# Attention outputs transposed in 32 by 32 blocks on VectorE instead of in 128 by 128 blocks on TensorE

## The chip, the core and the metric

One core of a Trainium2 chip runs the whole kernel. The metric is the device time of one execution in microseconds (us); lower is better.

## The reference, cut to what matters

One transformer block on `x` of shape (2, 2048, 256), all in float32: a modulated layer norm, causal attention with 16 query heads of width 16 that share 4 key and value heads (4 query heads to a group), an output projection, a gated residual, then a second modulated layer norm and a feed-forward part of width 1024.

```python
mod = (silu(c) @ wmod).reshape(2, 6, 1, -1)          # sa, ca, ga, sb, cb, gb; |ga|, |gb| kept >= 0.25
h = layernorm(x) * (1 + ca) + sa
q = (h @ wq.T).reshape(b, s, 4, 4, 16); k, v = (h @ wk.T), (h @ wv.T) as (b, s, 4, 16)
att = softmax(mask_causal(einsum('bsgmd,btgd->bgmst', q, k) / 4))
ctx = einsum('bgmst,btgd->bsgmd', att, v).reshape(b, s, 256)
x = x + ga * (ctx @ wo.T)
h = layernorm(x) * (1 + cb) + sb
x = x + gb * (relu(h @ W1 + b1) @ W2 + b2)
```

The change concerns the step from `att @ v` to `ctx @ wo.T`: the division by the softmax sums and the layout in which `ctx` reaches the projection.

## The kernel before, in words

**Tiling.** The tokens are cut in 8 chunks of 512, four per batch (`c` from 0 to 7; `local(c)` is its place in its batch). Each chunk has 4 rounds, one per group `g`. A round runs over the key tiles of 128 that the chunk may see: 4 in local chunk 0, 8, 12 and 16 in the later ones. One key tile of a round is a unit: four "scores" (one per head of the group, TensorE, bf16 parts), four exponentials (ScalarE, L902), four "values" products (TensorE, L1124) that add up in the PSUM bank `OUT_BANK`. The values weights hold a column of ones, so that each head's 32 PSUM partitions hold 16 outputs and the softmax sum, for 512 tokens in the free dimension.

**Beside the units.** Before a round can begin, its row maxima are needed: the "max" steps are 16 times (local chunk + 1) narrow score products whose maxima VectorE takes (L970 for full blocks, L975 with the causal mask). Three banks at a time are planned for them. Projections, the output projection and the feed-forward part of the neighbouring chunks are "fill" steps, put between the units. Column-tiled products ("narrow": four matmuls of 32 columns each, L1085, and values at L1124) use a quarter of the array each; fills such as q, kv, up and all transposes use the full array.

**What sets the order.** `make_plan` writes one list of steps; `fit` reorders four streams of it (scores, values, max steps, the rest) with a small model of the engines (`Model`), and each engine runs its own steps in that one order. So a step's place in the list is fixed when the program is built, and an engine that waits holds up everything behind it on that engine.

**The output path before.** When a round's values are complete, ScalarE copies `OUT_BANK` to `o_sb` (L917). Then, as the fill "oT", TensorE transposes `o_sb` in four 128 by 128 pieces into a shared PSUM bank (L1191). VectorE takes the reciprocal of the sums (L1058) and multiplies (L1060) into `ctx_tok`, with tokens on the partitions. After the fourth round, in the first round of the next chunk, the fill "ctxT" (two steps of four transposes, L1195) turns `ctx_tok` back, ScalarE copies each to `ctxT` (L951), and the fill "wo" multiplies by the gated output weights `wo_g` (narrow, L1085); VectorE adds it to the residual `xs` (L1074). The first values step of the next round waits for the copy `o_sb`.

**The end.** After the last round some "down" pieces of chunk 6 are kept back (`kept`, 8 of its 16) to keep TensorE busy: two between oT and ctxT, one between ctxT and wo, five while the second layer norm of chunk 7 is computed. Then follow hT, up and down of chunk 7.

Of the kernel before, what the change touches and what calls it, by code (L numbers as in the profile page):

```python
# [95 lines left out]
ROW_DMA, ROW_DMA_FIRST = 2300, 3500  # L96
STACK_DMA = 4500


# [42 lines left out]
class Model:  # L142
# [16 lines left out]
    def ready(self, step):  # L159
# [28 lines left out]
        if kind == "maxrows":  # L188
            return max(self.get("neg"), self.frees[-RING], min(self.free.values()))
        if kind == "ln2":  # L190
            return self.get("wo", step[1], step[2] // 2)
# [11 lines left out]
        if what in ("xT", "hT"):  # L203
            when.append(self.get("xn", "1" if what == "xT" else "2", c))
        elif what == "kv":
            when.append(self.get("h", "xT", c, DH - 1))
        elif what == "v":
            when.append(self.get("vT", c))
        elif what == "oT":
            when.append(self.get("o", GROUPS * c + n))  # L210
        elif what == "ctxT":
            when.append(self.get("oT", GROUPS * c + GROUPS - 1))
# [35 lines left out]
    def take(self, step):  # L248
# [28 lines left out]
        elif kind == "maxrows":  # L277
            self.frees.append(self.on_dve(P, self.on_pe(60, ready)))
            self.hold(step, self.frees[-1])
            self.done[("row", *step[1:])] = self.frees[-1] + (ROW_DMA if self.rows else ROW_DMA_FIRST)  # L280
            self.rows += 1
        elif kind in ("ln1", "ln2"):
            self.on_dve(D, max(ready, self.done.get(("x", step[1]), 0) if kind == "ln1" else 0))
# [14 lines left out]
        elif kind == "fill":  # L298
# [22 lines left out]
            elif what == "v":  # L321
                bank = self.done[("v", c)] = self.on_dve(CHUNK // 2, done)
            elif what == "oT":
                bank = self.done[("oT", GROUPS * c + n)] = self.on_dve(300, self.on_dve(110, done))
            elif what in ("ctxT", "up"):
                bank = self.done[("ctxT" if what == "ctxT" else "relu", c, n)] = self.on_act(1.1 * CHUNK, done)
            elif what in ("wo", "down"):
                bank = self.done[(what, c, n)] = self.on_dve(CHUNK, done)
# [29 lines left out]
def make_plan():  # L358
# [13 lines left out]
    def stats(kind, c):  # L372
        return [(kind, c, i) for i in range(CT)]
# [16 lines left out]
    for n, (c, g) in enumerate(rounds):  # L390
        begin, end = start[(c, g)], start[(c, g)] + tiles_of(c)
        pieces = []
        if n:

            pc, pg = rounds[n - 1]
            pieces += [("fill", "oT", pc, pg, 0)]
        if 0 < c < last:
# [7 lines left out]
        if c:  # L405
            before = c - 1
            if g == 0:
                pieces += fill("ctxT", before, DH) + fill("wo", before, CT // 2)
            elif g == 1:
# [6 lines left out]
            else:  # L416
                pieces += fill("down", before, CT // 2)[:2 * MT if c < last else MT]
                if before + CHUNKS <= last:
# [48 lines left out]

    kept = fill("down", last - 1, CT // 2)[MT:]
    steps = [("fill", "oT", *rounds[-1], 0)] + kept[:2] + fill("ctxT", last, DH) + kept[2:3] + fill("wo", last, CT // 2)
    steps += stats("ln2", last) + stats("xn2", last) + kept[3:] + fill("hT", last, DH)  # L470
    steps += fill("up", last, MT) + fill("down", last, CT // 2)
# [25 lines left out]
def adaln_block(nc, x, w_q, w_kv, w_o, w_up, b_up, w_down, b_down, cond, w_mod, out):  # L497
# [50 lines left out]
    vTs = tally(lambda s: ends(s) and s[1] == "kv")  # L548
    oTs = tally(lambda s: ends(s) and s[1] == "oT")
    biases = tally(lambda s: last_tile(s, "xn2"))  # L550
# [3 lines left out]
    with ExitStack() as ctx:  # L554
# [55 lines left out]
        o_sb = sb("o_sb", [P, CHUNK])  # L610
        inv_sum = sb("inv_sum", [P, CT, GH])
        ctx_tok = sb("ctx_tok", [P, CT, GROUPS, GH * HD])
        ctxT = sb("ctxT", [P, DH, CHUNK])
# [56 lines left out]
        s_apart = sem("waits_standing_alone")  # L670
        s_inv = sem("inv_sum_ready")

# [14 lines left out]

        def shape_oT(bank):

            return psum[:, bank, :].rearrange("p (i m v) -> p i m v", i=CT, m=GH)  # L690

# [186 lines left out]
        def _(act):  # L878
# [14 lines left out]
            for step in plan:  # L893
# [20 lines left out]
                elif round_ends(step):  # L914

                    act.wait_ge(s_pv, rounds.at(step))
                    nc.scalar.activation(o_sb[:], psum[:, OUT_BANK, :], ACT.Copy).then_inc(s_o, 1)  # L917
# [27 lines left out]
                elif what == "kv":  # L945
                    wait_filled(act, step)
                    nc.scalar.activation(vT[:], psum[0:P // 2, bank, :], ACT.Copy).then_inc(s_vT, 1)
                    split_high(step, DH)
                elif what == "ctxT":
                    wait_filled(act, step)  # L950
                    nc.scalar.activation(ctxT[:, n, :], src, ACT.Copy).then_inc(done, 1)  # L951
                elif what == "gate":
# [8 lines left out]
        def _(dve):  # L961
            for step in plan:
# [33 lines left out]
                elif kind in ("ln1", "ln2"):  # L996
# [6 lines left out]
                    if i == CT - 1:  # L1003
# [7 lines left out]
                        nc.vector.tensor_scalar(neg_mean[:], mv[:, :, 0], -1.0, None, ALU.mult).then_inc(s_ln, 1)  # L1011
                        nc.vector.tensor_scalar(var_eps[:], mv[:, :, 1], EPS, None, ALU.add).then_inc(s_var, 1)
                elif step == ("split", "qkv"):
                    for n, (parts, raw, _) in enumerate(split_weights("qkv")):
# [35 lines left out]
                elif what == "v":  # L1050
# [3 lines left out]
                                          .rearrange("p (t g d) -> p t g d", t=CT, g=GROUPS)).then_inc(done, 1)  # L1054
                elif what == "oT":
                    o = shape_oT(bank)
                    wait_filled(dve, step)
                    nc.vector.reciprocal(inv_sum[:], o[:, :, :, HD]).then_inc(s_inv, 1)  # L1058
                    dve.wait_ge(s_inv, oTs.at(step))
                    nc.vector.tensor_tensor(ctx_tok[:, :, n, :].rearrange("p i (m d) -> p i m d", m=GH),  # L1060
                                            o[:, :, :, 0:HD],
                                            inv_sum[:].unsqueeze(3).to_broadcast([P, CT, GH, HD]),
                                            ALU.mult).then_inc(done, 1)
                elif what in ("xT", "hT"):
# [14 lines left out]
        def _(pe):  # L1079
# [15 lines left out]
            for step in plan:  # L1095
# [87 lines left out]
                elif what == "v":  # L1183
                    wait_apart(pe, s_vT, vTs.at(fill_end("kv", c, 0)))
                    for i in range(CT):
                        last = nc.tensor.transpose(to[:, slices(i, GROUPS * HD)], vT[:, slices(i)],
                                      ident[0:GROUPS * HD, 0:GROUPS * HD])
                elif what == "oT":
                    pe.wait_ge(s_o, GROUPS * c + n + 1)
                    for i in range(CT):  # L1190
                        last = nc.tensor.transpose(to[:, slices(i)], o_sb[:, slices(i)], ident[:])  # L1191
                elif what == "ctxT":
# [60 lines left out]
```

## Time and profile before

| | |
|---|---|
| median of 3 runs | 1150.5 us (1148.92 to 1150.96) |
| the profiled execution, its own time | 1149.57 us |
| its span in the profile | 1147.9 us |
| TensorE busy | 95% of the span |
| VectorE busy | 73% |
| ScalarE busy | 67% |
| GpSimd busy | 17% |

How to read it: PE is TensorE's matmuls, PEld its weight loads, DVE is VectorE, ACT is ScalarE, POOL is GpSimd. The span is the time from the first to the last instruction. Matmuls are pipelined, so the duration of one matmul row is longer than the time after which the next one can start; the chain of work that ended last shows the steps from start to start. A float32 matmul of the program shows as two instructions in the profile.

### The profile page before, as it was taken

What the parts mean: (1) busy time and instruction counts of PE and PEld (TensorE: products, weight loads), DVE (VectorE), ACT (ScalarE), POOL (GpSimd) and SP (SyncE); (2) the same over time, 40 slices, a digit from 0 to 9 for tenths busy, and PEclk for the clock granted to TensorE, in tenths of its full rate; (3) what the DMA queues carried; (4) which work ended last, traced back from release to release, by engine and by line L of the source; (5) the groups of instructions that cost most, each with busy time, mean ns of one, the idle gap of its engine ahead of it and who ended that gap; (6) DMA issues with size and microseconds to landing.
All of it is one profiled execution on the core that took longest, in us unless ns stands there. A gap on an engine that the chain in (4) does not pass through costs nothing.

```text
span 1147.9 us, 38350 instructions
## 1 busy us (share of the span) xinstructions
PE 1085.5 (95%) x16320; PEld 586.5 (51%) x16320; DVE 836.5 (73%) x2250; ACT 766.0 (67%) x1583; POOL 193.6 (17%) x351
## 2 busy tenths in 40 slices
PE   6588999999999999999989989999999999999978
PEld 5343555554555454544555645574555554454445
DVE  3789877978779898872667777798877988887020
ACT  5356775578764778777774577547876477877941
POOL 4342211112010112100241051111211001110020
PEclk9799999999999999999999999999999999999999
DMA  9600040104000004000122204000400000000000
GB/s 273 96 4 2 22 51 2 40 3 71 2 3 11 31 3 67 6 2 3 40 43 30 90 10 63 3 21 3 65 8 3 11 13 3 2 3 2 3 20 19
DMA packets 32379, 32.79 MB, mean 29 GB/s; under 512 B 4560, under 2 KB 31440, under 8 KB 32208
## 3 DMA queue, kind: packets, MB, share of 16 engines
q1 hardware_dynamic: 31664, 29.81, 13.4%
q8 instruction: 129, 2.11, 0.8%
q10 hardware_dynamic: 544, 0.53, 0.1%
q14 instruction: 42, 0.34, 0.1%
HBM read 10.10 MB, written 4.19 MB: 12 GB/s over the span
## 4 chain that ended last, share of the span: by engine, by line
PE 78%; ACT 11%; DVE 3%; issue 2%; POOL 1%; POOLq 0%; DVEq 0%; ACTq 0%
PE psum L1085 46%; PE psum L1124 19%; ACT probs L902 7%; PE psum L1091 4%; PE psum L1092 3%; PE psum L1093 3%; ACT xn L910 1%; DVE row_max L970 1%; PE psum L1191 1%; ACT hT L939 1%; PE psum L1173 1%; ACT h_part L942 1%; ACT o_sb L917 1%; DVE scratch L975 1%; PE psum L1195 1%
## 5 line engine op out<-in xcount | busy, mean ns | idle before, releaser
L902 ACT ACTIVATE probs<-psum 128x512 f32<-128x512 f32 (+3 forms) x1280 | 597.9, 540 | 258.2 <-PE psum L1085 254.7
L970 DVE TENSOR_REDUCE row_max<-psum 128x1 f32<-128x512 f32 x768 | 500.2, 684 | 71.7 <-PE psum L1085 68.7
L1085 PE MATMUL psum<-k_stack,q_stack 96*32 96x512 bf16 (+3 forms) x5120 | 403.5, 351 | 6.1 <-DVE rest L1048 2.1
L1085 PE MATMUL psum<-q_stack,k_stack 98*32 98x512 bf16 (+3 forms) x5120 | 390.6, 349 | 10.5 <-issue 5.5
L1124 PE MATMUL psum<-probs,values 128*32 128x512 f32 (+3 forms) x2560 | 295.8, 532 | 13.8 <-POOL probs L872 6.0
L975 DVE CUSTOM_DVE_ANT_0 scratch<-psum,causal 128x128 bf16<-128x128 f32 (+3 forms) x512 | 241.8, 483 | 63.0 <-issue 48.4
L1085 PEld LDWEIGHTS psum<-k_stack,q_stack 96*32 96x32 bf16 x5120 | 146.9, 96 | 191.2 <-issue 54.9
L872 POOL TENSOR_SCALAR_AFFINE_SELECT probs<-probs 128x256 f32<-128x256 f32 x256 | 103.3, 408 | 761.5 <-ACT probs L902 759.6
L1085 PEld LDWEIGHTS psum<-q_stack,k_stack 98*32 98x32 bf16 x5120 | 147.4, 96 | 161.1 <-issue 36.8
L1085 PE MATMUL psum<-wdown_g,relu 128*32 128x256 f32 x2048 | 131.8, 379 | 0.0
L1124 PEld LDWEIGHTS psum<-probs,values 128*32 128x32 f32 x2560 | 77.6, 110 | 65.4 <-ACT o_sb L917 13.5
L1085 PEld LDWEIGHTS psum<-wdown_g,relu 128*32 128x32 f32 x2048 | 69.5, 110 | 37.9 <-issue 3.0
L957 ACT ACTIVATE relu<-psum,bup 128x512 f32<-128x512 f32 x64 | 44.0, 687 | 58.4 <-PE psum L1093 58.4
L1074 DVE TENSOR_TENSOR xs<-psum,xs 128x512 f32<-128x512 f32 x32 | 22.1, 690 | 66.6 <-PE psum L1085 66.5
L1091 PE MATMUL psum<-h_part,wup 128*128 128x512 f32 x128 | 55.0, 430 | 4.1 <-issue 1.9
L1067 DVE TENSOR_TENSOR h_part<-hT,h_part 128x512 fp32r<-128x512 f32 x32 | 22.1, 692 | 44.8 <-ACT h_part L942 44.8
L1092 PE MATMUL psum<-h_part,wup 128*128 128x512 f32 x128 | 51.4, 402 | 0.0
L1093 PE MATMUL psum<-h_part,wup 128*128 128x512 f32 x128 | 51.2, 400 | 0.0
L975 DVE DVE_READ_ACCUMULATOR2_ANT row_max<- 128x1 f32 x512 | 42.0, 82 | 0.0
L910 ACT ACTIVATE xn<-xs,shift,rstd 128x256 f32<-128x256 f32 x64 | 34.1, 602 | 9.8 <-POOL shift L828 9.7
L864 POOL TENSOR_TENSOR part<-rest,part 128x512 bf16<-128x512 f32 x24 | 27.7, 1161 | 58.6 <-ACT part L927 58.5
L1091 PEld LDWEIGHTS psum<-h_part,wup 128*128 128x128 f32 x128 | 24.5, 192 | 17.7 <-ACT probs L902 4.9
(88 smaller groups left out, 596.8 us busy)
## 6 DMA issues: line engine op xcount, KB each, us to landing
q_stack<-part SPq DMA_DIRECT2D x96, 128.0 KB, 4.7
xs<-x SPq DMA_DIRECT2D x8, 512.0 KB, 3.8
out<-xs SPq DMA_DIRECT2D x16, 256.0 KB, 2.1
k_stack<-part SPq DMA_DIRECT2D x48, 64.0 KB, 3.3
wdown_g<-w_down SPq DMA_DIRECT2D x2, 1024.0 KB, 9.9
relu<-w_mod SPq DMA_DIRECT2D x1, 1024.0 KB, 7.8
probs<-w_up SPq DMA_DIRECT2D x1, 1024.0 KB, 10.4
relu<-w_mod ACTq DMA_DIRECT2D x1, 512.0 KB, 5.6
```

The lines of the kernel that those rows point to most:

```text
L864: nc.gpsimd.tensor_tensor(part[2][:, n, :], rest[:, n, :], part[1][:, n, :], ALU.subtract).then_inc(s_lo, 1)
L872: nc.gpsimd.affine_select(out=p, in_=p, compare_op=ALU.is_ge, fill=0.0, base=0, pattern=[[0, 2], [1, P]], channel_multiplier=-1).then_inc( ...
L902: nc.scalar.activation(probs[:, u % PROBS, h, first:], psum[:, bank_of[step], first:], ACT.Exp, scale=SCALE).then_inc(s_exp, 1)
L910: last = nc.scalar.activation(xn[:, i, :], xs[:, c % CHUNKS, i, :], ACT.Identity, scale=rstd[:, i:i + 1], bias=shift[:, i:i + 1])
L957: nc.scalar.activation(relu[:, n, :], src, ACT.Relu, bias=bup[:, n:n + 1]).then_inc(done, 1)
L970: nc.vector.tensor_reduce(to, psum[:, bank, :], AX_X, ALU.max).then_inc(s_max_free, 1)
L975: nc.vector.tensor_tensor_reduce(scratch[:, n % RING, 0:wide], psum[:, bank, 0:wide], causal[:, CHUNK - wide:], 1.0, NEG, ALU.add, ALU.max ...
L1085: last = nc.tensor.matmul(to[slices(t, VW)], w[:, slices(t, VW)], moving, start=start, stop=stop, skip_group_check=True)
L1091: nc.tensor.matmul(to, w[0], h[0], start=start, stop=False)
L1092: nc.tensor.matmul(to, w[1], h[0], start=False, stop=False)
L1093: return nc.tensor.matmul(to, w[0], h[1], start=False, stop=stop)
L1124: last = nc.tensor.matmul(psum[slices(m, VW), OUT_BANK, first:], values[:, key_tile(c, j), g, :], probs[:, u % PROBS, m, first:], start=(j ...
```

## The change

The fills oT and ctxT go. In their place VectorE has one step "turn" per round, on the same `o_sb`: it transposes all 32 by 32 blocks of `o_sb` at once (128 by 512), takes the reciprocal of the 16 sums per partition, multiplies into `ctx_tok`, and in every second round transposes `ctx_tok` in 32 by 32 blocks straight into `ctxT`. `ctx_tok` now holds two groups only. Since the blocks stay in their 32 partitions, the rows of `ctxT` come in another order, and the rows of `w_o` are put in that order on the host. ScalarE's copy into `o_sb` waits for the turn of the round before; the projection waits for the turns of rounds 1 and 3. At the end ten "down" pieces are kept back instead of eight: five behind the turn, ahead of wo, and five, as before, while the layer norm is computed.

```diff
+KEPT = 10
@@ Model.take
+        elif kind == "turn":
+            _, c, g = step
+            self.done[("oT", GROUPS * c + g)] = self.on_dve(CHUNK, ready)
+            self.on_dve(CHUNK // 2, self.dve + DVE_LATENCY)
+            if g % DH:
+                self.done[("ctxT", c, g // DH)] = self.on_dve(CHUNK, self.dve + DVE_LATENCY)
@@ make_plan
-            pieces += [("fill", "oT", pc, pg, 0)]
+            pieces += [("turn", pc, pg)]
...
-                pieces += fill("ctxT", before, DH) + fill("wo", before, CT // 2)
+                pieces += fill("wo", before, CT // 2)
...
-                pieces += fill("down", before, CT // 2)[:2 * MT if c < last else MT]
+                pieces += fill("down", before, CT // 2)[:2 * MT if c < last else 2 * MT - KEPT]
...
-    kept = fill("down", last - 1, CT // 2)[MT:]
-    steps = [("fill", "oT", *rounds[-1], 0)] + kept[:2] + fill("ctxT", last, DH) + kept[2:3] + fill("wo", last, CT // 2)
-    steps += stats("ln2", last) + stats("xn2", last) + kept[3:] + fill("hT", last, DH)
+    kept = fill("down", last - 1, CT // 2)[-KEPT:]
+    steps = [("turn", *rounds[-1])] + kept[:KEPT // 2] + fill("wo", last, CT // 2)
+    steps += stats("ln2", last) + stats("xn2", last) + kept[KEPT // 2:] + fill("hT", last, DH)
@@ buffers
-        inv_sum = sb("inv_sum", [P, CT, GH])
-        ctx_tok = sb("ctx_tok", [P, CT, GROUPS, GH * HD])
+        inv_sum = sb("inv_sum", [P, CHUNK // VW])
+        o_tok = sb("o_tok", [P, CHUNK // VW, VW])
+        ctx_tok = sb("ctx_tok", [P, CHUNK // VW, DH, HD])
@@ scalar
+                    if (c, g) != (0, 0):
+                        act.wait_ge(s_turn, turn_at(*before_round(c, g), 1))
                     act.wait_ge(s_pv, rounds.at(step))
                     nc.scalar.activation(o_sb[:], psum[:, OUT_BANK, :], ACT.Copy).then_inc(s_o, 1)
...
-                elif what == "ctxT":
-                    wait_filled(act, step)
-                    nc.scalar.activation(ctxT[:, n, :], src, ACT.Copy).then_inc(done, 1)
@@ vector
+                elif kind == "turn":
+                    _, c, g = step
+                    wait_past(dve, s_turn, turn_at(c, g, 0))
+                    dve.wait_ge(s_o, GROUPS * c + g + 1)
+                    nc.vector.transpose(o_tok[:].rearrange("p b v -> p (b v)"), o_sb[:]).then_inc(s_turn, 1)
+                    dve.wait_ge(s_turn, turn_at(c, g, 1))
+                    nc.vector.reciprocal(inv_sum[:], o_tok[:, :, HD]).then_inc(s_turn, 1)
+                    dve.wait_ge(s_turn, turn_at(c, g, 2))
+                    nc.vector.tensor_tensor(ctx_tok[:, :, g % DH, :], o_tok[:, :, 0:HD],
+                                            inv_sum[:].unsqueeze(2).to_broadcast([P, CHUNK // VW, HD]),
+                                            ALU.mult).then_inc(s_turn, 1)
+                    if g % DH:
+                        if c:
+                            wait_filled(dve, fill_end("wo", c - 1, CT // 2 - 1))
+                        dve.wait_ge(s_turn, turn_at(c, g, 3))
+                        nc.vector.transpose(ctxT[:, g // DH, :],
+                                            ctx_tok[:].rearrange("p b s d -> p (b s d)")).then_inc(s_turn, 1)
...
-                elif what == "oT":
-                    o = shape_oT(bank)
-                    wait_filled(dve, step)
-                    nc.vector.reciprocal(inv_sum[:], o[:, :, :, HD]).then_inc(s_inv, 1)
-                    dve.wait_ge(s_inv, oTs.at(step))
-                    nc.vector.tensor_tensor(ctx_tok[:, :, n, :].rearrange("p i (m d) -> p i m d", m=GH),
-                                            o[:, :, :, 0:HD],
-                                            inv_sum[:].unsqueeze(3).to_broadcast([P, CT, GH, HD]),
-                                            ALU.mult).then_inc(done, 1)
@@ tensor
-                elif what == "oT":
-                    pe.wait_ge(s_o, GROUPS * c + n + 1)
-                    for i in range(CT):
-                        last = nc.tensor.transpose(to[:, slices(i)], o_sb[:, slices(i)], ident[:])
-                elif what == "ctxT":
-                    wait_drained(pe, "oT", c, GROUPS - 1)
-                    for i in range(CT):
-                        last = nc.tensor.transpose(to[:, slices(i)], ctx_tok[:, i].rearrange("p g d -> p (g d)")[:, slices(n)],
-                                      ident[:])
...
                         if n == 0 and piece == 0:
-                            wait_drained(pe, "ctxT", c, k)
+                            pe.wait_ge(s_turn, turn_at(c, DH * k + 1, 4))
@@ kernel
+    w_o = np.asarray(L0_attn_wo).T.reshape(DH, DH, GH, HD, D).transpose(0, 2, 1, 3, 4).reshape(D, D)
```

## Rows read from the trace of the kernel before

**Rows 1.** The page, part 1: busy time of each engine.

```profile
PE 1085.5 (95%) x16320; PEld 586.5 (51%) x16320; DVE 836.5 (73%) x2250; ACT 766.0 (67%) x1583; POOL 193.6 (17%) x351
```

**Rows 2.** Busy time by stretch: 0:50 start, then chunks 0 to 7, then the end.

```profile
core 0: us, PE busy (x) PEld busy (x) DVE busy (x) ACT busy (x) POOL busy (x), PEclk, DMA share, GB/s
...
50.00:101.00 51.00, 41.23 (x712) 20.09 (x712) 41.60 (x155) 26.47 (x68) 19.53 (x38) 0.90 0.06 8
101.00:224.00 123.00, 120.19 (x1858) 65.66 (x1862) 101.69 (x284) 79.74 (x168) 21.41 (x40) 1.00 0.14 23
224.00:382.00 158.00, 155.81 (x2410) 82.70 (x2406) 130.88 (x322) 111.54 (x231) 21.30 (x40) 1.00 0.11 22
...
568.00:650.00 82.00, 75.79 (x1170) 46.67 (x1166) 59.18 (x205) 45.43 (x103) 20.52 (x39) 1.00 0.24 39
```

**Rows 3.** The page, part 4: the chain that ended last, by engine.

```profile
PE 78%; ACT 11%; DVE 3%; issue 2%; POOL 1%; POOLq 0%; DVEq 0%; ACTq 0%
```

**Rows 4.** Groups by line: the instructions of the output path (columns as in part 5).

```profile
L1191 PE MATMUL psum<-ident,o_sb 128*128 128x128 f32 x128 | 20.8, 285 | 1.4 <-ACT o_sb L917 1.0 <-DVE row_max L970 0.2
...
L1060 DVE TENSOR_TENSOR ctx_tok<-psum,inv_sum 128x256 f32<-128x256 f32 x32 | 13.6, 424 | 1.1
...
L1195 PE MATMUL psum<-ident,ctx_tok 128*128 128x128 f32 x64 | 9.7, 281 | 1.1 <-ACT hT L939 0.9 <-ACT probs L902 0.2
L951 ACT ACTIVATE ctxT<-psum 128x512 f32<-128x512 f32 x16 | 9.0, 598 | 3.3 <-PE psum L1195 3.3
L1058 DVE RECIPROCAL inv_sum<-psum 128x16 f32<-128x16 f32 x32 | 8.0, 250 | 18.1 <-PE psum L1191 18.1
```

**Rows 5.** The chain in order of time, 1050:1148 (start us, us, what).

```profile
1049.87 0.43 PE psum L1085 x8
...
1066.50 0.65 PE psum L1085 x12
1067.15 0.59 PE psum L1191 x4
1067.74 0.55 PE psum L1085 x8
1068.28 0.86 PE psum L1124 x8
...
1101.80 1.02 PE psum L1195 x8
```

**Rows 6.** Groups by line: other VectorE instructions, as neighbours for the new ones.

```profile
L1067 DVE TENSOR_TENSOR h_part<-hT,h_part 128x512 fp32r<-128x512 f32 x32 | 22.1, 692 | 44.8 <-ACT h_part L942 44.8
...
L982 DVE TENSOR_REDUCE neg_max<-row_max 128x16 f32<-128x16 f32 (+3 forms) x32 | 6.3, 196 | 0.9
...
L1030 DVE SCALAR_TENSOR_TENSOR gate<-relu 128x1024 f32<-128x1024 f32 x1 | 1.2, 1225 | 0.0
...
L1017 DVE TENSOR_TENSOR wkv<-probs,wkv 128x256 fp32r<-128x256 f32 x1 | 0.4, 425 | 0.8 <-ACT wkv L922 0.8
```

**Rows 7.** Chunk 0, 76:98: busy time as in group 2.

```profile
76.00:98.00 22.00, 18.00 (x298) 8.01 (x298) 20.90 (x65) 10.45 (x27) 9.75 (x17) 1.00 0.01 3
```

**Rows 8.** The chain in 76:98, by line.

```profile
by line: DVE row_max L970 44.7%; issue 16.0%; DVE scratch L975 12.7%; PE psum L1085 9.9%; DVE neg_parts L985 6.1%; DVE row_max L975 4.8%; PE psum L1124 3.5%; POOL probs L872 1.9%; DVE neg_max L982 1.8%; DVE neg_parts L987 0.6%
```

**Rows 9.** Waits, whole span (engine line waited for: us, times, longest).

```profile
ACT probs L902 <- PE psum L1085: 254.7, 327, 13.6
...
PEld psum L1085 <- ACT probs L902: 65.0, 218, 0.8
...
PEld psum L1085 <- DVE row_max L970: 42.1, 136, 1.3
```

**Rows 10.** The end in order of time, 1090:1148 (start, us, instruction, idle before it).

```profile
1097.36 1.14 PE L1124 MATMUL psum<-probs,values 128*32 128x256 f32 x16 [0.92 <-ACT probs L902]
...
1098.56 0.60 ACT L917 ACTIVATE o_sb<-psum 128x512 f32<-128x512 f32 x1 [1.24 <-PE psum L1124]
...
1099.30 0.63 PE L1191 MATMUL psum<-ident,o_sb 128*128 128x128 f32 x4 [0.80 <-ACT o_sb L917]
...
1103.63 3.64 PE L1085 MATMUL psum<-wo_g,ctxT 128*32 128x256 f32 x64
...
1106.87 4.23 PEld L1085 LDWEIGHTS psum<-wdown_g,relu 128*32 128x32 f32 x80
1107.09 4.50 PE L1085 MATMUL psum<-wdown_g,relu 128*32 128x256 f32 x80
```

**Rows 11.** The chain in 50:1148, by line.

```profile
by line: PE psum L1085 48.4%; PE psum L1124 19.5%; ACT probs L902 7.3%; PE psum L1091 4.1%; PE psum L1092 3.4%; PE psum L1093 3.4%; issue 1.7%; ACT xn L910 1.5%; DVE row_max L970 1.4%; PE psum L1191 1.2%; ACT hT L939 1.0%; PE psum L1173 0.8
```

More of the change, by code:

```diff
@@ L189, in ready @@
             return max(self.get("neg"), self.frees[-RING], min(self.free.values()))
+        if kind == "turn":
+            return self.get("o", GROUPS * step[1] + step[2])
         if kind == "ln2":
@@ L208, in ready @@
             when.append(self.get("vT", c))
-        elif what == "oT":
-            when.append(self.get("o", GROUPS * c + n))
-        elif what == "ctxT":
-            when.append(self.get("oT", GROUPS * c + GROUPS - 1))
         elif what == "wo":
@@ L322, in take @@
                 bank = self.done[("v", c)] = self.on_dve(CHUNK // 2, done)
-            elif what == "oT":
-                bank = self.done[("oT", GROUPS * c + n)] = self.on_dve(300, self.on_dve(110, done))
-            elif what in ("ctxT", "up"):
-                bank = self.done[("ctxT" if what == "ctxT" else "relu", c, n)] = self.on_act(1.1 * CHUNK, done)
+            elif what == "up":
+                bank = self.done[("relu", c, n)] = self.on_act(1.1 * CHUNK, done)
             elif what in ("wo", "down"):
@@ L548, in adaln_block @@
     vTs = tally(lambda s: ends(s) and s[1] == "kv")
-    oTs = tally(lambda s: ends(s) and s[1] == "oT")
+    turned = Tally(plan, lambda s: 3 + s[2] % DH if s[0] == "turn" else 0)
     biases = tally(lambda s: last_tile(s, "xn2"))
@@ L670, in adaln_block @@
         s_apart = sem("waits_standing_alone")
-        s_inv = sem("inv_sum_ready")
+        s_turn = sem("outputs_turned")
         def unit_columns(c, j):
@@ L686, in fill_end, with before_round, turn_at @@
             return ("fill", what, c, n, PIECES.get(what, 1) - 1)
-        def shape_oT(bank):
-            return psum[:, bank, :].rearrange("p (i m v) -> p i m v", i=CT, m=GH)
+        def before_round(c, g):
+            return (c, g - 1) if g else (c - 1, GROUPS - 1)
+        def turn_at(c, g, plus):
+            return turned.at(("turn", c, g), plus - 3 - g % DH)
         def wait_past(eng, semaphore, value):
@@ L914, in _ @@
                 elif round_ends(step):
+                    _, c, g, _ = step
+                    if (c, g) != (0, 0):
+                        act.wait_ge(s_turn, turn_at(*before_round(c, g), 1))
                     act.wait_ge(s_pv, rounds.at(step))
@@ L1054, in _ @@
                                           .rearrange("p (t g d) -> p t g d", t=CT, g=GROUPS)).then_inc(done, 1)
-                elif what == "oT":
-                    o = shape_oT(bank)
-                    wait_filled(dve, step)
-                    nc.vector.reciprocal(inv_sum[:], o[:, :, :, HD]).then_inc(s_inv, 1)
-                    dve.wait_ge(s_inv, oTs.at(step))
-                    nc.vector.tensor_tensor(ctx_tok[:, :, n, :].rearrange("p i (m d) -> p i m d", m=GH),
-                                            o[:, :, :, 0:HD],
-                                            inv_sum[:].unsqueeze(3).to_broadcast([P, CT, GH, HD]),
-                                            ALU.mult).then_inc(done, 1)
                 elif what in ("xT", "hT"):
@@ L1187, in _ @@
                                       ident[0:GROUPS * HD, 0:GROUPS * HD])
-                elif what == "oT":
-                    pe.wait_ge(s_o, GROUPS * c + n + 1)
-                    for i in range(CT):
-                        last = nc.tensor.transpose(to[:, slices(i)], o_sb[:, slices(i)], ident[:])
-                elif what == "ctxT":
-                    wait_drained(pe, "oT", c, GROUPS - 1)
-                    for i in range(CT):
-                        last = nc.tensor.transpose(to[:, slices(i)], ctx_tok[:, i].rearrange("p g d -> p (g d)")[:, slices(n)],
-                                      ident[:])
                 elif what == "wo":
@@ L1238 @@
     w_kv = np.concatenate([np.asarray(L0_attn_wv), by_channel(np.asarray(L0_attn_wk), GROUPS)], 0).T
+    w_o = np.asarray(L0_attn_wo).T.reshape(DH, DH, GH, HD, D).transpose(0, 2, 1, 3, 4).reshape(D, D)
     arrays = {
-        "x": np.asarray(L0_attn_x), "w_q": w_q, "w_kv": w_kv, "w_o": np.asarray(L0_attn_wo).T,
+        "x": np.asarray(L0_attn_x), "w_q": w_q, "w_kv": w_kv, "w_o": w_o,
         "w_up": np.asarray(L0_ffn_W1), "b_up": np.asarray(L0_ffn_b1).reshape(MT, P).T,
```

## The prediction

> **What bounds the kernel.** I read the busy shares first: TensorE is at work for 95% of the span, VectorE for 73%, ScalarE for 67% [rows 1]. Cut by chunk, TensorE reaches 97 to 99% in chunks 1 and 2 (the later chunks of each batch look the same), and only 81% in chunk 0 and 92% in chunk 4 [rows 2]. The chain that ended last agrees: TensorE holds 78% of it, ScalarE 11%, VectorE 3% [rows 3]. So the kernel runs at TensorE's pace nearly everywhere, and each instruction taken off its queue should pay. The second thing to see is that VectorE is not idle: 131 of 158 us in chunk 2, 83% [rows 2]. It would be the next bound.
>
> **What leaves TensorE.** 128 transpositions of oT and 64 of ctxT go [rows 4]. Their busy time there (20.8 + 9.7 us) counts overlapping matmuls, so I take the start-to-start time from the chain: a group of four at L1191 holds it for 0.59 us, the eight of ctxT for 1.02 us [rows 5]. 32 x 0.59 = 18.9 us, 8 x 1.02 = 8.2 us. Beyond that, the eight narrow matmuls behind such a group take 0.55 us where eight elsewhere take 0.43 [rows 5]: 0.12 us to get back to the narrow form. Some groups stand beside other full-array work and save nothing there; I take 20 of 40: 2.4 us. TensorE also stood idle 1.0 us ahead of L1191 for the copy `o_sb` [rows 4]; that wait goes too. Together 30.5 us.
>
> Not all of it counts. Three of the 32 groups fall in 76:98 or just behind, where VectorE is busy 20.9 of 22.0 us [rows 7] and its maxima hold 45% of the chain [rows 8]: TensorE's 3 x 0.59 = 1.8 us are no gain there. In chunk 4, at 92%, and in other rounds where a group is off the chain I take off another 1.8 us. That leaves 26.9 us.
>
> **What VectorE gains and loses.** Per round it loses 250 + 424 ns [rows 4]. It gains a 128x512 float32 transposition, T, a reciprocal of 16 elements, a product of 256, and in every second round a second T. The last two have close rows: 196 ns for 16 elements read from SBUF and 250 from PSUM, so 0.23 us; 425 ns for 256 elements from SBUF [rows 6]. No row shows T. The floor is a plain float32 operation of the same 512 elements, 692 ns; as the other bound I take one that goes through twice as many, 1225 ns, and for the worst twice that, 2.45 us [rows 6]. I take 0.69: in and out are the same 512 elements, all from SBUF, as in that row. Per round 1.5 x 0.69 + 0.23 + 0.42 - 0.67 = 1.0 us more, 33 us in all: VectorE goes from 836 to about 869 us, 77% of a shorter span. In chunk 2 that is 135 of some 154 us, 88%: still under the 95% of 76:98.
>
> The Trainium skill ("Vector Engine (DVE) Microarchitecture Reference", the section on the reshape front-end) says that the 32 by 32 transposition is pipelined to sustain one element per cycle and lane. By it T would be that of the plain row and the sum stays as it is; no run here shows it yet.
>
> Where VectorE has room the 1.0 us costs only through its order. A turn is one block on VectorE's queue: T + 0.7 = 1.4 us after rounds 0 and 2, 2T + 0.7 = 2.1 us after 1 and 3, and the maxima behind it wait. In chunk 2 a round of 39.5 us has 48 max steps, one per 0.82 us, and three banks are planned for them, so TensorE can go on for about 2.5 us before it needs one. Both turns fit, but a queue at 83% is seldom empty, and TensorE's loads already wait 42 us for row maxima [rows 9]. Bounds: nothing, and the whole 1.0 us in 28 rounds, 29 us. I take 0.15 us a turn, near the lower end because both turns are shorter than the cover: 4.2 us. In chunk 0, where VectorE is the bound, the whole 1.0 us counts, three times: 3.1 us. A gain in this term (shorter occupation than 0.69) is possible but small.
>
> **Edits at nothing.** ScalarE loses 16 copies, 9.0 us [rows 4]; it is not what TensorE waits for most, and I count nothing. Its new wait ahead of the `o_sb` copy (the exponentials queue behind it) asks for a transposition that belongs to the round before, a whole round earlier in all chunks but the first; if VectorE is late in chunk 0, the exponentials wait, and TensorE after them, a microsecond at most there. The first values step of a round waits for the copy as before. Shared banks come free with 48 fills fewer, which can only help. SP's and POOL's queues keep every instruction; the weight load has other rows and the same size. No fill is late for a turn, since VectorE no longer waits for TensorE there but for ScalarE's copy, one step earlier. That `fit` makes a new order all through is worth plus or minus 3 us, in the range only.
>
> **The end.** Before: `o_sb` is copied at 1098.56, TensorE idle 0.80 us, four transpositions, two down pieces, eight transpositions, one piece, and wo begins at 1103.63 [rows 10]. After: five pieces start when values end; five take 4.5 us (80 matmuls) [rows 10], to about 1103.1. The turn starts at 1099.16 and takes 2.1 us, to 1101.3, and is hidden; with T of 1.23 us it ends at 1102.4 and is hidden still. Two of the five pieces came out of the round before. The removed 0.63, 1.02 and 0.80 us are in the sum above. From wo on nothing changes, the five pieces beside the layer norm included.
>
> **Sum.** 26.9 - 4.2 - 3.1 = 19.6 us. Against the profiled execution's own time, 1149.57: 1130.0. The median of the three runs stands 0.9 us above it, so 1130.9, rounded to 1131.
>
> **Rivals.**
>
> *The freed time turns into waits for ScalarE.* TensorE's loads wait 65 us for exponentials [rows 9], and the transpositions now fill such gaps. For it: L1191 has 1.2% of the chain, 13.2 of its 18.9 us [rows 11]; in that share ctxT has 5.7 of 8.2. Against it: ScalarE itself waits 255 us for TensorE's scores [rows 9], so it can follow, and it loses 9 us of its own. Gain 18.9 - 3.1 - twice 4.2 (fewer gaps to hide a late VectorE) = 7.4, with half of the exits and waits 9.1: 1141.
>
> *VectorE's block stalls TensorE (slower).* Its place is the maxima behind each turn, its price what a turn lasts beyond 2.5 us: 16 x (2T + 0.7 - 2.5), and above T = 1.8 also 16 x (T - 1.8). It eats the 23 us that are left without my 4.2 at T = 1.6 us. At T = 1.23 it costs 10.7 us and chunk 0 2.4 more: 1140. At T = 2.45: 16 x 3.1 + 16 x 0.65 = 60, chunk 0 8 more: 1195. For it: no float32 transposition is in the trace, and VectorE is at 83%. Against it: no row of an elementwise operation with 512 elements exceeds 0.7 us.
>
> The Trainium skill speaks against moving such work: "VectorE: DVE Perf Modes", the rules for kernel authors, advises TensorE for a 128 by 128 transposition that may end in PSUM, and to keep the number of chained VectorE operations low; here it rises from two to three or four. The same page gives 390 ns for TensorE's, standing alone; four in 0.59 us [rows 5] are far cheaper, and by that figure the sum would be an estimated 75 us of gain, which the row excludes.
>
> *Little happens.* The new order undoes the gain by chance: 1150.
>
> **Chances.** A measurement of this kernel tells about 0.2% (2.3 us) from no change. Forecast (1124 to 1136): 0.52. Better than that (VectorE's stalls nil, all exits count, up to 30 us): 0.07. Gain half returned, to ScalarE or to a T near 1.23 (1136 to 1148): 0.25. No change: 0.05. Slower, T above 1.6 or a stall of that size: 0.11. So faster 0.84, same 0.05, slower 0.11. The range of 8 in 10 is 1122 to 1148: it leaves out the slower case, no change and a part of the best.
>
> **What would show it.** TensorE's busy time down by some 25 us, the transpositions at L1191 and L1195 gone, T at 0.6 to 0.75 us, VectorE's busy time near 869 us, chunk 2 4 us shorter, chunk 0 2 to 3 us longer, wo directly behind five down pieces. I am wrong if T is over 1.2 us, if TensorE's waits for row maxima rise by over 15 us, or if its idle time grows by what it lost.

## The result, and the profile after

The changed kernel takes 1143.94 us (median of 7 runs, 1143.31 to 1147.48) against 1149.98 us for the kernel before, measured beside it: ratio 0.995, 95% interval 0.9936 to 0.9963. The forecast was a gain of 19 us, to 1131, with a range from 1122 to 1148; 6 us came, a change clear of the noise, so the direction was right and the size was three times too large.

The page of the changed kernel, parts 1 and 4, in the form of [rows 1, 3]:

```profile
PE 1067.4 (93%) x16128; PEld 570.6 (50%) x16128; DVE 869.3 (76%) x2298; ACT 758.1 (66%) x1567; POOL 194.2 (17%) x351
...
PE 73%; ACT 13%; DVE 4%; issue 3%; POOL 1%; DMA 1%; SPq 0%; DVEq 0%; POOLq 0%; ACTq 0%
```

The work moved as forecast: VectorE stands at 869.3 us, the number of the prediction, and TensorE's busy time fell by 18.1 us with its 192 transpositions (some 25 were forecast). But the span fell only by 4.9 us (1147.9 to 1143.0): TensorE's idle time rose from 62 to 76 us, and its share of the chain fell from 78 to 73%, with ScalarE and VectorE up.

The groups of the turn, by line, and a plain float32 operation of 512 elements beside them (columns as in [rows 4]):

```profile
L1026 DVE STREAM_TRANSPOSE o_tok<-o_sb 128x512 f32<-128x512 f32 x32 | 22.5, 703 | 36.9 <-ACT o_sb L928 36.9
...
L1030 DVE TENSOR_TENSOR ctx_tok<-o_tok,inv_sum 128x256 f32<-128x256 f32 x32 | 16.3, 509 | 1.1
L1037 DVE STREAM_TRANSPOSE ctxT<-ctx_tok 128x512 f32<-128x512 f32 x16 | 11.4, 712 | 1.6
L1028 DVE RECIPROCAL inv_sum<-o_tok 128x16 f32<-128x16 f32 x32 | 8.1, 254 | 1.1
...
L1084 DVE TENSOR_TENSOR h_part<-hT,h_part 128x512 fp32r<-128x512 f32 x32 | 22.4, 699 | 36.0 <-ACT h_part L953 35.7
```

The unknown of the forecast, T, is 0.70 us, as taken. The 36.9 us of idle time before L1026 are two waits in the last chunk, where VectorE has nothing else to do.

Busy time by stretch, one chunk each (chunks 0, 1, 2 and 4; columns and stretches as in [rows 2]):

```profile
50.00:103.20 53.20, 41.25 (x704) 20.76 (x708) 45.46 (x160) 25.96 (x68) 19.77 (x38) 0.82 0.05 6
103.20:228.10 124.90, 120.36 (x1842) 64.84 (x1842) 107.66 (x290) 79.25 (x168) 21.25 (x40) 0.97 0.13 23
228.10:386.00 157.90, 153.35 (x2384) 80.20 (x2378) 135.37 (x329) 110.58 (x229) 21.27 (x40) 1.00 0.12 21
570.40:649.70 79.30, 73.50 (x1142) 42.75 (x1142) 62.84 (x208) 43.38 (x100) 20.37 (x39) 1.00 0.24 39
```

Chunk 2, where TensorE was "98% busy" before [rows 2], lasts as long as before, 157.9 us, with the transpositions gone; its idle time went from 2.2 to 4.6 us. The forecast had it 4 us shorter. Chunk 0 is 2.2 us longer, chunk 1 is 1.9 us longer where a gain was expected (its granted clock is 0.97 in place of 1.00), chunk 4 is 2 to 3 us shorter.

What opens the gaps can be read in order of time. In chunk 0, instructions of VectorE and TensorE around the turn at 80.33 (start, us, instruction, idle time before it and what ended it):

```profile
79.92 1.13 PE L1102 MATMUL psum<-k_stack,q_stack 96*32 96x512 bf16 x20
80.33 0.70 DVE L1026 STREAM_TRANSPOSE o_tok<-o_sb 128x512 f32<-128x512 f32 x1
81.06 0.25 DVE L1028 RECIPROCAL inv_sum<-o_tok 128x16 f32<-128x16 f32 x1
81.35 0.56 DVE L1030 TENSOR_TENSOR ctx_tok<-o_tok,inv_sum 128x256 f32<-128x256 f32 x1
81.95 0.71 DVE L1037 STREAM_TRANSPOSE ctxT<-ctx_tok 128x512 f32<-128x512 f32 x1
82.59 0.52 DVE L983 CUSTOM_DVE_ANT_0 scratch<-psum,causal 128x384 bf16<-128x384 f32 x1
...
83.17 0.40 PE L1102 MATMUL psum<-k_stack,q_stack 96*32 96x256 bf16 x4 [2.12 <-DVE row_max L983]
```

The turn holds VectorE from 80.33 to 82.66; TensorE has issued its max products ahead and then stands still for 2.12 us, until the first maximum behind the turn is done. The granted clock (third number from the right) falls behind that gap, from one of its two levels (2.4 GHz, shown as 1.00) to the other (1.2 GHz, 0.50), in the next stretches:

```profile
80.00:84.00 4.00, 1.67 (x36) 0.82 (x28) 3.90 (x10) 0.26 (x1) 1.63 (x2) 0.90 0.00 0
84.00:88.00 4.00, 3.61 (x40) 1.41 (x42) 3.88 (x13) 0.74 (x4) 0.81 (x2) 0.50 0.03 6
88.00:92.00 4.00, 4.00 (x76) 2.12 (x68) 3.98 (x12) 2.71 (x6) 0.68 (x2) 0.75 0.00 0
```

In the kernel before it stays at 1.00 there:

```profile
84.00:88.00 4.00, 3.08 (x60) 1.32 (x60) 4.00 (x13) 2.03 (x5) 0.98 (x3) 1.00 0.02 4
```

In chunk 2 most of the idle time is TensorE waiting for ScalarE (3.7 of the 4.6 us). Here four normalising activations keep the exponentials waiting:

```profile
265.21 2.07 ACT L918 ACTIVATE xn<-xs,shift,rstd 128x256 f32<-128x256 f32 x4
...
267.18 1.56 ACT L910 ACTIVATE probs<-psum 128x512 f32<-128x512 f32 x3
...
267.82 0.40 PE L1102 MATMUL psum<-q_stack,k_stack 98*32 98x512 bf16 x4 [0.79 <-ACT probs L910]
```

### The profile page after: what moved, and what is told of

It is laid out like the page before. It is cut to its first block, busy times and chain, and to the rows that moved or that the text cites. A ratio compares the mean times of both kernels' runs of the same rounds, so it can differ in the third digit from the quotient of the medians.

```text
span 1143.0 us, 38026 instructions
## 1 busy us (share of the span) xinstructions
PE 1067.4 (93%) x16128; PEld 570.6 (50%) x16128; DVE 869.3 (76%) x2298; ACT 758.1 (66%) x1567; POOL 194.2 (17%) x351
## 4 chain that ended last, share of the span: by engine, by line
PE 73%; ACT 13%; DVE 4%; issue 3%; POOL 1%; DMA 1%; SPq 0%; DVEq 0%; POOLq 0%; ACTq 0%
PE psum L1102 45%; PE psum L1141 18%; ACT probs L910 8%; PE psum L1108 4%; PE psum L1109 3%; PE psum L1110 3%; ACT xn L918 2%; DVE row_max L978 2%; ACT hT L950 1%; ACT h_part L953 1%; DVE scratch L983 1%; DMA q_stack<-part 1%; ACT o_sb L928 1%; POOL probs L880 0%; DVE stats L1010 0%
## 5 line engine op out<-in xcount | busy, mean ns | idle before, releaser
L1102 PEld LDWEIGHTS psum<-q_stack,k_stack 98*32 98x32 bf16 x5120 | 150.1, 97 | 172.7 <-ACT probs L910 36.7
L1108 PE MATMUL psum<-h_part,wup 128*128 128x512 f32 x128 | 56.3, 440 | 7.1 <-ACT probs L910 4.1
L1109 PE MATMUL psum<-h_part,wup 128*128 128x512 f32 x128 | 52.2, 408 | 0.0
L1110 PE MATMUL psum<-h_part,wup 128*128 128x512 f32 x128 | 51.9, 406 | 0.0
L1026 DVE STREAM_TRANSPOSE o_tok<-o_sb 128x512 f32<-128x512 f32 x32 | 22.5, 703 | 36.9 <-ACT o_sb L928 36.9
L1084 DVE TENSOR_TENSOR h_part<-hT,h_part 128x512 fp32r<-128x512 f32 x32 | 22.4, 699 | 36.0 <-ACT h_part L953 35.7
```

The lines of the kernel that those rows point to most:

```text
L1102: last = nc.tensor.matmul(to[slices(t, VW)], w[:, slices(t, VW)], moving, start=start, stop=stop, skip_group_check=True)
L1108: nc.tensor.matmul(to, w[0], h[0], start=start, stop=False)
L1109: nc.tensor.matmul(to, w[1], h[0], start=False, stop=False)
L1110: return nc.tensor.matmul(to, w[0], h[1], start=False, stop=stop)
```

## The experiments

Ratios are to the kernel before, timed beside each run, with their 95% interval; the changed kernel has 0.9950 (0.9936 to 0.9963). Differences between two runs are taken from their ratios, times 1150 us; by the intervals, each is good to 2 or 3 us.

**1. Is it the new order, or VectorE?** Two switches: the order of the kernel before with turns in place of oT, and light turns, on one block of 32 columns, which leave out 15 of 16 blocks of the attention output (VectorE's load then is 838 us in the new order and 842 in the old one; it was 836.5 before).

```diff
-    plan, bank_of, user_before = make_plan()
+    plan, bank_of, user_before = old_order()   # plan of the kernel before, oT -> turn, ctxT dropped
```

```diff
-    nc.vector.transpose(o_tok[:].rearrange("p b v -> p (b v)"), o_sb[:])
+    nc.vector.transpose(o_tok[:, 0, :], o_sb[:, 0:VW])
...
-    nc.vector.reciprocal(inv_sum[:], o_tok[:, :, HD])
+    nc.vector.reciprocal(inv_sum[:, 0:1], o_tok[:, 0, HD:HD + 1])
```

(the product and the second transposition are cut in the same way).

> The change with the order of work of the kernel before: each turn stands where that kernel had its transpositions, the TensorE steps of oT and ctxT are simply left out, eight down pieces are kept back. Output as the reference. Theory S (the new order that the planner writes costs the missing gain, by crowding the second round of each chunk and opening TensorE gaps in chunk 0): 1132 to 1138 us, TensorE at full clock through chunk 0. Theory V (VectorE's 33 us more hold up the maxima, in whatever order): 1141 to 1146, as the changed kernel. Theory P (the transpositions stood in TensorE time that other engines would have kept idle): 1141 to 1146 too.

Measured: 1150.9 us, ratio 1.0020 (1.0005 to 1.0034).

> As old_order, but each turn works on one block of 32 columns only (four small VectorE instructions, some 0.7 us in place of 1.4 or 2.1), so that VectorE has about the load of the kernel before; 15 of 16 blocks of the attention output are left out. Theory V: 1125 to 1132, the gain that was forecast for TensorE alone. Theory S: within 4 us of old_order. Theory P: 1140 to 1145, although neither engine carries the transpositions.

Measured: 1141.3 us, 0.9925 (0.9913 to 0.9937).

> The changed kernel in its own order, each turn on one block of 32 columns only; 15 of 16 blocks of the attention output are left out. Theory V: 1125 to 1132. Theory S: 1139 to 1143, since the order stays. Theory P: 1140 to 1145.

Measured: 1139.5 us, 0.9913 (0.9901 to 0.9925).

Old_order lies above all three forecasts. Both light runs lie within 1 us of the band of theory P (the transpositions stood in time that other engines would have kept TensorE idle), and far above that of theory V. The theory that the new order costs the gain falls: with equal work, the old order is 8 us slower than the new one and has no gain left at all. VectorE's extra time has a price that depends on the order, 10.9 us in the old one and 4.3 us in the new one. And the largest part of the miss is in the third run. TensorE without its transpositions and VectorE as lightly loaded as before, which the forecast had put at 27 us of gain, gives 10.0. The lower granted clock is not what took the rest: old_light has the mean clock of the kernel before (0.988; the changed kernel has 0.981) and gains only 8.6 us.

```profile
PE 1064.2 (94%) x16128; PEld 575.7 (51%) x16128; DVE 837.9 (74%) x2299; ACT 758.0 (67%) x1567; POOL 194.0 (17%) x351
...
224.10:381.80 157.70, 153.11 (x2384) 80.45 (x2378) 131.75 (x329) 110.68 (x229) 21.27 (x40) 1.00 0.12 22
```

That is this run's page, part 1, and its chunk 2: 157.7 us again, with no transposition on TensorE and only light turns in it.

**2. VectorE's price upwards.** The first transposition of each turn done twice.

> The changed kernel with the first transposition of every turn done twice: 32 x 0.7 = 22.5 us more on VectorE. Theory V: 1153 to 1166, a price near that of the added time. Theory S and P: under 5 us more, save for 2 to 3 us in chunk 0, where VectorE is the bound.

Measured: 1163.8 us, 1.0115 (1.0097 to 1.0133). VectorE's busy time rises by 26.5 us over the changed kernel, the run by 19.0 (0.9950 to 1.0115): 0.72 us per us, where the step from light to full turns (31.4 us of busy time) cost 0.14. The price is far higher for the next 3% of load. Load is not all that changed, though: each turn also became 0.7 us longer as a block, and the product took longer, 686 ns in place of 509, 5.7 us in all, waiting for GpSimd (see the last section). Which of these makes the price was not told apart. In its chunk 2: VectorE 139.7 of 162.9 us, and TensorE idle for 7.2.

```profile
232.70:395.60 162.90, 155.70 (x2385) 82.26 (x2378) 139.73 (x333) 110.96 (x229) 21.24 (x40) 0.99 0.12 21
```

**3. TensorE's price.** The kernel before with each transposition of oT and ctxT issued twice (the same line changes in both).

```diff
-                    for i in range(CT):
+                    for i in (*range(CT), *range(CT)):
                         last = nc.tensor.transpose(to[:, slices(i)], o_sb[:, slices(i)], ident[:])
```

> The kernel before, with each of the 192 transpositions of oT and ctxT issued twice to the same place: 27 us more on TensorE by start-to-start times, no new wait. Theory T (TensorE is the bound and each microsecond on it counts, which the forecast took): 1172 to 1180 us. Theory G (TensorE has gaps of some 5% that overlapping matmul records hide, opened by waits for ScalarE and VectorE, and the transpositions stood in them): 1155 to 1168, clearly less than the added time.

Measured: 1164.9 us, 1.0124 (1.0102 to 1.0146), 14.3 us more. The added time is less than the 27 us of the expectation. In this run's chain, a doubled group of oT and a doubled pair of groups of ctxT take:

```profile
1078.78 1.03 PE psum L1191 x8
...
1114.33 1.90 PE psum L1195 x16
```

Against 0.59 and 1.02 us [rows 5] that is 0.44 and 0.88 us more, or 32 x 0.44 + 8 x 0.88 = 21 us: a transposition added behind others costs 0.11 us, without the step to and from the narrow form. So the price is 14.3 / 21 = 0.68 us per us (0.56 to 0.80 by the interval). From the other side (new_light) it was 10.0 for the 27.1 us that went (18.9 + 8.2), or 0.37. A microsecond on TensorE is worth less than a microsecond here, in both directions, although its busy share stands at 95%.

What its weight loads wait for moves with it. For exponentials, in order: the doubled kernel, the kernel before [rows 9], the changed kernel, new_light:

```profile
PEld psum L1085 <- ACT probs L902: 57.5, 196, 0.8
...
PEld psum L1085 <- ACT probs L902: 65.0, 218, 0.8
...
PEld psum L1102 <- ACT probs L910: 76.7, 245, 1.3
...
PEld psum L1105 <- ACT probs L911: 79.8, 254, 1.3
```

The less work TensorE has, the longer its products wait for ScalarE.

**4. ScalarE's blocks.** Normalising activations on 32 of 256 columns; the other 224 are left out.

```diff
-    last = nc.scalar.activation(xn[:, i, :], xs[:, c % CHUNKS, i, :], ACT.Identity,
+    last = nc.scalar.activation(xn[:, i, 0:VW], xs[:, c % CHUNKS, i, 0:VW], ACT.Identity,
```

> The changed kernel with the 64 normalising activations on 32 of 256 columns; the other 224 columns of the normalised input are left out (zeros), so ScalarE has 20 to 28 us less and its blocks of four shrink from 2.1 us to under 1. Theory G with ScalarE's blocks as the main cause of TensorE's gaps: 1130 to 1138. If only VectorE opens them: 1141 to 1145.

Measured: 1141.2 us, 0.9919 (0.9906 to 0.9933). That is the band of "only VectorE opens them", but the run is no clean test: ScalarE's busy time fell by only 11 us, about half of what was assumed or less, and the run by 3.6 us.

> act_light and new_light together: the normalising activations on 32 of 256 columns and each turn on one block of 32 columns, the rest of both left out. Theory G: the gaps of both engines shrink and the time comes to 1122 to 1130, close to what the forecast gave TensorE alone. If TensorE's own work were the floor after new_light: 1136 to 1140.

Measured: 1133.8 us, 0.9852 (0.9837 to 0.9867). 11.3 us come back when both engines are lighter; alone they gave 4.3 and 3.6. So TensorE's waits are for both, and neither engine alone is the bound. The band for this run (1122 to 1130) was missed by 4 us: what still holds TensorE with both made light was not isolated.

**5. Without ScalarE's copy.** VectorE transposes straight from PSUM.

```diff
-                    nc.scalar.activation(o_sb[:], psum[:, OUT_BANK, :], ACT.Copy).then_inc(s_o, 1)
...
-                    nc.vector.transpose(o_tok[:].rearrange("p b v -> p (b v)"), o_sb[:])
+                    nc.vector.transpose(o_tok[:].rearrange("p b v -> p (b v)"), psum[:, OUT_BANK, :])
...
-                            pe.wait_ge(s_o, GROUPS * c + g)
+                            pe.wait_ge(s_turn, turn_at(*before_round(c, g), 1))
```

> The changed kernel without ScalarE's copy: VectorE transposes straight from the PSUM bank of the outputs, the next round's values wait for that transposition, and the planner's model is told so. Output as the reference. ScalarE has 19.8 us less, VectorE the same. Theory G: TensorE waits less for exponentials, 1130 to 1140. Against it, if the wait of the values for VectorE's queue (up to three maxima, 2 us, in place of ScalarE's exponentials) weighs more: 1145 to 1160.

Measured: 1155.8 us, 1.0040 (1.0022 to 1.0058). The run loses. The 19.7 us of copies that ScalarE no longer makes do not pay for what came with it. Values that wait behind VectorE's queue of maxima are the likely cost, but the order changes with it too, and the two are not told apart.

**6. Block length or sum of work?** The second transposition as a step of its own, later; and the product on GpSimd.

> The changed kernel with the same VectorE work in shorter blocks: the second transposition of rounds 1 and 3 is a step of its own, put later in the order (ahead of wo), so that no turn holds VectorE over 1.5 us; the planner's model also counts the reciprocal. Output as the reference. If the length of the block makes VectorE's price: 1139 to 1142 us, near the 1139.5 of the light turns. If only the sum of VectorE's work does: 1143 to 1146.

Measured: 1146.7 us, 0.9967 (0.9956 to 0.9979). Shorter blocks do not help. This is 2 us above the changed kernel, within the noise, and just above the second band; whether the new place of the step ahead of wo took back what shorter blocks gave was not isolated.

> split_turn with the product by the reciprocals on GpSimd (busy 17%), which takes 32 x 0.5 = 16 us off VectorE. Output as the reference. If VectorE's work has a price near the 0.14 us per us between light and full turns: 2 us better than split_turn; near the 0.88 of the doubled one: up to 14 us better. Worse than split_turn by 2 to 6 us if GpSimd's masks wait behind a late turn.

Measured: 1142.5 us, 0.9941 (0.9929 to 0.9952): 3 us better than split_turn for 18 us off VectorE's busy time, again near the low price, and level with the changed kernel.

**7. When a turn is ordered.** `fit` orders a step that needs no TensorE time as soon as its input is there, even where its engine has a queue. Two lines of the model:

```diff
         if kind == "turn":
-            return self.get("o", GROUPS * step[1] + step[2])
+            return max(self.get("o", GROUPS * step[1] + step[2]), self.dve)
...
         if kind in ("xn1", "xn2"):
-            return self.get("rstd", kind[2], step[1])
+            return max(self.get("rstd", kind[2], step[1]), self.act)
```

> The changed kernel with one thing changed in the planner's model: turns and normalising activations are ordered only once their engine is free by the model, so exponentials and maxima that are under way go first. Output as the reference. If TensorE's gaps come from these blocks being ordered too early (16 of the gaps stand behind them): 1135 to 1141. If the fills behind them come too late instead: 1146 to 1152.

Measured: 1135.4 us, 0.9869 (0.9856 to 0.9881), 9.3 us below the changed kernel by the ratios, with the same instructions and the same VectorE load. It beats both kernels. The page, part 1, and its chunk 2:

```profile
PE 1066.2 (94%) x16128; PEld 567.3 (50%) x16128; DVE 869.3 (77%) x2298; ACT 758.4 (67%) x1567; POOL 195.4 (17%) x351
...
225.70:381.40 155.70, 154.16 (x2386) 78.55 (x2378) 135.38 (x329) 110.58 (x229) 21.32 (x40) 1.00 0.11 22
```

TensorE's idle time in that chunk is 1.5 us in place of 4.6, and the chunk is 2.2 us shorter at the same VectorE time of 135.4. On average a turn now begins 6.5 us after the copy it needs has started, in place of 3.4.

> polite and split_turn together. If both help: 1132 to 1139. If the order is worth more than the block length, it follows polite.

Measured: 1144.2 us, 0.9947 (0.9935 to 0.9960): the two together lose what the order alone had given, against both forecasts. The traces say where: from the last `o_sb` copy of chunk 3 to that of chunk 5, polite takes 197.6 us (564.37 to 762.01) and polite_split 208.6 (564.57 to 773.12). That is the whole difference. Why these two chunks, and no other, lose is open.

**8. Whose debt was it?**

> The kernel before, its normalising activations ordered only once ScalarE is free by the planner's model; it has no turns, and its transpositions stay on TensorE. Output as the reference. If the missing gain is a debt of the new order alone: 1149 to 1152. If the order was poor before too: 1139 to 1145, and the change is worth about as much beside it as before.

Measured: 1148.3 us, 0.9985 (0.9974 to 0.9996): the kernel before gains 1.7 us (0.5 to 3.0) from the half of the edit that applies to it. That is just under the band for a debt of the new order alone; most of the debt came with the turns.

> The changed kernel, only the turns ordered once VectorE is free by the model. Output as the reference. If the turns' early place, ahead of row maxima, costs the missing gain: 1134 to 1139. If the activations do: 1142 to 1146.

Measured: 1139.0 us, 0.9904 (0.9886 to 0.9921).

> The changed kernel, only the normalising activations ordered once ScalarE is free by the model. Output as the reference. If they cost the missing gain: 1134 to 1139. If the turns do: 1142 to 1146.

Measured: 1141.8 us, 0.9925 (0.9906 to 0.9943).

> The order of polite, each turn on one block of 32 columns only; 15 of 16 blocks of the attention output are left out. If VectorE's 31 us more still cost what they cost in the changed kernel's order: 1130 to 1132. If the late turns have made them free: 1134 to 1136. With a price of 0.5 us per us or more: under 1122.

Measured: 1132.1 us, 0.9845 (0.9823 to 0.9867).

Of the 9.3 us, placing the turns later gives 5.3 alone; the activations give 2.9 alone, which is hardly clear of the noise. In the better order VectorE's 28 us more cost 2.8 us, and the intervals overlap. With both kernels ordered in that way the change is worth 13.3 us (0.9985 to 0.9869), about two thirds of the forecast.

## Why the prediction missed

**The bound (wrong, the step that failed).** "The kernel runs at TensorE's pace nearly everywhere, and each instruction taken off its queue should pay": 26.9 us were entered at full price on the strength of a busy share of 97 to 99% [rows 2]. Experiments 1 and 3 give that term 10 us, at 0.37 us per us, and 0.68 in the other direction. What the runs show in place of the missing 17 us is waiting: with the transpositions gone and VectorE light, the waits of TensorE's loads for exponentials rise from 65.0 to 79.8 us, and with the transpositions doubled they fall to 57.5 (the loads run beside matmuls, so the two sums need not match). In a stream with a fixed order, a transposition that is taken out moves the next product closer to a bank that ScalarE or VectorE has not freed yet, and it waits there. The busy share could not show that room: the rows of matmuls overlap (a transposition's row lasts 285 ns [rows 4], and the next one adds 0.11 us), so a short gap lies under the row before it. That reading of the busy share is argued; the price is measured. The warning stood in [rows 9], where the loads waited 65 us for exponentials and 42 for row maxima.

**The signs of being wrong.** None of the three came true as written: T is 0.70 us, TensorE's idle time grew by 13 us while its busy time fell by 18, and the loads' waits for row maxima at the narrow products rose by 10 us, from 59 to 69 (both forms of the maximum). They were too coarse to tell this failure. The sign that did tell was chunk 2, which was to be 4 us shorter and is not.

**The second rival was the case.** "The freed time turns into waits for ScalarE" was priced at 1141 with a chance of 0.25, half of the forecast's 0.52. It was right in kind, though the waits are for VectorE as well (experiment 4), and the time came 3 us above it.

**VectorE's load (right, the last microseconds by luck).** T is 0.70, the reciprocal 0.25, and the total 869.3 us. By their own rows the turns add more than the 33 us forecast, 58.3 - 21.6 = 36.7, mostly because the product took 509 ns and not 0.42 us. The total counts overlapping rows once and rose by only 32.8 us. The price was 4.2 + 3.1 = 7.3 us in the forecast; it is 4.3 us between light and full turns, so this term was 3 us too dear and gave back a part of the first error: 10.0 - 4.3 = 5.7 us, which is what came. The cover of 2.5 us behind a turn is not there in chunk 0: the turn at 80.33 lasted 2.3 us and left TensorE 2.12 us without work. That was assumed for this chunk (2.2 us longer, against 2 to 3 forecast). The low price suggests that the cover held in the other chunks; no run measured it.

**Edits at nothing.** "That `fit` makes a new order all through is worth plus or minus 3 us" was far too small. Orders with the same instructions lie at 1.0020, 0.9950 and 0.9869, 17 us apart, nearly three times the effect of the change itself. That the measured time lies inside the range of 8 in 10 owes something to this: in the order of the kernel before, the change would have gained nothing.

**The end (right).** In the trace after, five down pieces start at 1094.02, the turn ends at 1097.3 and is hidden behind them:

```profile
1094.02 4.53 PE L1102 MATMUL psum<-wdown_g,relu 128*32 128x256 f32 x80
1094.34 0.60 ACT L928 ACTIVATE o_sb<-psum 128x512 f32<-128x512 f32 x1 [1.28 <-PE psum L1141]
1095.04 0.71 DVE L1026 STREAM_TRANSPOSE o_tok<-o_sb 128x512 f32<-128x512 f32 x1 [30.99 <-ACT o_sb L928]
...
1098.33 3.66 PE L1102 MATMUL psum<-wo_g,ctxT 128*32 128x256 f32 x64
```

**The slower rival (did not happen).** It needed T above 1.6 us. Its mechanism is real all the same: new_double has blocks of 2.1 and 2.8 us, its loads wait 87 us for row maxima at the narrow products in place of 69, and it ends slower than the kernel before. The Trainium skill ("VectorE: DVE Perf Modes", the rules for kernel authors), which would leave the transposition on TensorE, is not borne out by this case in either order that was tuned for turns, and is in the old order (1.0020).

The Trainium skill page cited for T ("Vector Engine (DVE) Microarchitecture Reference", the reshape front-end: one element per cycle and lane) agrees with the trace: 703 ns for 512 elements, beside 699 ns for the plain operation of the same size at L1084.

## What to carry to other kernels

A busy share of 97% on a pipelined matmul engine is not a bound: before pricing work taken off it at full value, look at what its weight loads wait for, and price the work by issuing it twice in the kernel at hand. Take the added time from start to start in that run's own trace (here 21 us and not 27, which made 0.68 us per us), and expect less when the work is taken out (0.37 here). When work moves to an engine with a queue, where it stands in that queue can matter more than how much it is; two lines that made the planner wait until that engine is free were worth more than the move. And an engine's price per microsecond is not one number: VectorE's was 0.14 for the step up to this load, 0.36 for the same step in the old order, and 0.72 for the next step, with longer blocks.

## What the runs showed of the hardware that was not expected

The product at L1030 took 424 ns in the kernel before, where one input was in PSUM [rows 4]; now both are in SBUF, and its mean is 509. 28 of the 32 still take 424 to 428 ns; the other four make the difference. In order of time, VectorE and GpSimd in the round where it was longest:

```profile
136.59 0.25 DVE L1028 RECIPROCAL inv_sum<-o_tok 128x16 f32<-128x16 f32 x1
136.63 2.37 POOL L844 TENSOR_TENSOR xs<-xs,bdown_g 128x1024 f32<-128x1024 f32 x1 [2.18 <-ACT xn L918]
136.88 2.41 DVE L1030 TENSOR_TENSOR ctx_tok<-o_tok,inv_sum 128x256 f32<-128x256 f32 x1
139.21 0.68 DVE L983 CUSTOM_DVE_ANT_0 scratch<-psum,causal 128x512 bf16<-128x512 f32 x1
```

It starts 0.25 us into GpSimd's addition over `xs` and ends 0.29 us behind it: 2.41 us for 0.42 us of work, with the row maxima behind it. At 974.42 the transposition (one SBUF input) ran in 0.70 us beside another such addition, while the product behind it, at 975.44, took 0.82 us and ended 0.27 us behind that addition; so the form with two SBUF inputs is what waits. The Trainium skill ("SBUF — State Buffer", the section on its two sides) says that VectorE and GpSimd share a port pair that an instruction with two SBUF inputs and a GpSimd operation that reads SBUF take from each other for the whole instruction; the trace agrees. Here it cost 2.7 us of VectorE's time in all (32 x 0.085) and was no large part of the miss. But a hit lasts until GpSimd's instruction is over, and the forecast, which took the 425 ns of a lone row, had no place for it.
